# VectorE's order of work in an attention loop, and the loop over batches written out

**Trace summary.** The page is one execution under the profiler, slowest core; times in us unless marked ns, Lnnn a source line. Parts: engine busy times, 40 slices in busy tenths (PEclk is TensorE's granted clock), DMA queues, the critical chain, the costliest instruction groups (busy, mean ns, idle before and its releaser), DMA issues. The chain is left out here.

```text
span 3486.5 us, 57165 instructions
## 1 busy us (share of the span) xinstructions
PE 3214.8 (92%) x17154; PEld 2546.8 (73%) x17154; DVE 2489.2 (71%) x3749; ACT 1950.5 (56%) x3427; POOL 1313.0 (38%) x2153
## 2 busy tenths in 40 slices
PE   8999995899999999999999997859999999999998
PEld 6888883567667776767767675648888878888876
DVE  6767775799899898989999896325555555555544
ACT  2222223788788787878788785314444444444434
POOL 0000000026666666666666666642222222222222
PEclk9999996999999999999999999989999999999999
DMA  6666666456566665656566565236777777777775
GB/s 247 223 228 224 223 227 174 113 139 176 156 164 161 158 168 156 168 153 175 156 164 162 158 167 168 95 99 193 213 207 210 208 210 217 210 206 218 215 247 205
DMA packets 339104, 641.55 MB, mean 184 GB/s; under 512 B 39008, under 2 KB 137888, under 8 KB 335024
## 3 DMA queue, kind: packets, MB, share of 16 engines
q1 hardware_dynamic: 301152, 574.51, 53.8%
q0 software_dynamic: 34112, 47.45, 7.5%
q10 hardware_dynamic: 3600, 16.78, 1.2%
HBM read 422.90 MB, written 215.94 MB: 183 GB/s over the span
## 5 line engine op out<-in xcount | busy, mean ns | idle before, releaser
L987 DVE TENSOR_REDUCE att_neg_max<-att_ps_s 128x1 f32<-128x1024 f32 x512 | 599.9, 1213 | 54.5 <-PE att_ps_s L760 54.3
L877 ACT ACTIVATE sh_plain_room<-att_ps_s,att_neg_max 128x1024 f32<-128x1024 f32 x512 | 570.2, 1115 | 120.0 <-DVE att_neg_max L987 96.8
L760 PE MATMUL att_ps_s<-sh_room 64*128 64x512 f32 x3072 | 439.6, 419 | 73.3 <-ACT sh_plain_room L877 38.7
L1075 POOL DMA_INDIRECT slots<-att_entry,att_slot x384 | 394.6, 1028 | 155.0 <-issue 99.9
L760 PEld LDWEIGHTS att_ps_s<-sh_room 64*128 64x128 f32 x3072 | 285.9, 190 | 184.1 <-issue 143.2
L86 PE MATMUL exp_ps_ab<-sh_room 128*128 128x512 f32 x792 | 322.9, 408 | 13.7 <-DVE exp_z L220 8.6
L923 DVE SCALAR_TENSOR_TENSOR sh_plain_room<-sh_plain_room,att_weight 128x1024 f32<-128x1024 f32 x256 | 326.3, 1275 | 0.0
L716 PE MATMUL att_ps_t<-att_ident,sh_plain_room 128*128 128x128 f32 x2048 | 296.4, 279 | 27.7 <-ACT sh_room L815 18.7
L1598 POOL DMA_INDIRECT total<-exp_ye,exp_rows x64 | 107.4, 1679 | 555.8 <-ACT exp_ye L1467 442.4
L88 PE MATMUL exp_ps_ab<-sh_room 128*128 128x512 f32 x792 | 311.3, 393 | 0.0
L87 PE MATMUL exp_ps_ab<-sh_room 128*128 128x512 f32 x792 | 310.8, 392 | 0.0
(11 more groups left out here) (279 smaller groups left out, 7984.2 us busy)
## 6 DMA issues: line engine op xcount, KB each, us to landing
sh_plain_room<-in_w_t SPq DMA_DIRECT2D x64, 1408.0 KB, 6.3
sh_room<-k_parts SPq DMA_DIRECT2D x260, 256.0 KB, 5.3
sh_room<-v_parts SPq DMA_DIRECT2D x64, 1024.0 KB
sh_room<-q_parts SPq DMA_DIRECT2D x260, 128.0 KB, 4.8
v_parts<-proj_v_out SPq DMA_DIRECT2D x64, 512.0 KB, 3.3
x_parts<-att_x_t SPq DMA_DIRECT2D x64, 512.0 KB, 2.9
sh_plain_room<-in_w_t SPq DMA_DIRECT2D x64, 512.0 KB, 4.3
sh_room<-x_parts SPq DMA_DIRECT2D x15, 2048.0 KB, 12.7
```

The costliest lines, as they stand in the source:

```text
L760: last = nc.tensor.matmul(ps_s[s][:, cols], q_buf[q % 2][rows, q_part, q_cols], k_buf[q % 2][rows, k_part, cols], start=m == 0, stop=m == 2)
L877: nc.scalar.activation(prob[s][i][:], ps_s[s][:], ACT.Exp, bias=neg_max[:, s, i : i + 1], accum_out=total).then_inc(exp_done[s], 1)
L987: nc.vector.tensor_reduce(neg_max[:, s, i : i + 1], ps_s[s][:], AX.X, ALU.max, negate=True).then_inc(max_done[s], 1)
L1075: nc.gpsimd.indirect_dma_start(slots, bass.IndirectOffsetOnAxis(ap=slot[four][:, c : c + 1], axis=0), entry[four][:, c, :], None, bounds_c ...
```

**Timings so far.**

| what | value |
| --- | --- |
| median of 3 runs | 3489.07 us (3482.97 to 3490.59) |
| the profiled execution's own time | 3488.26 us |
| span of the profiled execution | 3486.5 us |
| TensorE busy | 3214.8 us (92% of the span) |
| VectorE busy | 2489.2 us (71%) |
| ScalarE busy | 1950.5 us (56%) |
| GpSimd busy | 1313.0 us (38%) |
| mean granted TensorE clock | 0.978 |
| from 1000 to 1400 us (attention): TensorE, VectorE, ScalarE, GpSimd busy | 377.94, 366.62, 318.87, 254.00 us of 400 |

**Task.**

```python
q = (x @ wq.T).reshape(b, t, NH2, HALF)          # k likewise, then rotary embedding
scores = jnp.einsum('bhtd,bhsd->bhts', q, k) / SCALING
probs = jax.nn.softmax(scores, axis=-1).reshape(b, H, 2, t, t)
diff = probs[:, :, 0] - lam * probs[:, :, 1]
attn = jnp.einsum('bhts,bhsd->bhtd', diff, v)
attn = attn * jax.lax.rsqrt(jnp.mean(attn * attn, axis=-1, keepdims=True) + EPS) * subln_weight
x = layernorm(x + attn.reshape(b, t, e) @ wout.T)
scores = jax.nn.softmax(x @ gate_w.T, axis=-1)
gate_vals, idx = jax.lax.top_k(scores, 6)
fe = idx.reshape(-1)
pos = cumsum(onehot(fe), axis=0)[fe] - 1         # place of a token in its expert's list
buf[fe, pos] = token                             # dropped where pos >= 128
```

**Patch.** In `dve_turns` VectorE's work of a turn is put in another order. The reciprocal of the second softmax's mass stays first; the product that makes the weight comes behind the low part of the split. The layer norm's `bn_stats` moves from the end of piece 1 to piece 2, behind the low part. The sum over `hit_pos` (the position sums) moves from before the reading of the gate's logits to behind the difference. In piece 2 `max_index` (the places of the top values) moves behind the difference. Apart from that the loops over batches 1 to 7 on all five engines are written out, so that the values that semaphores are compared with are constants, and the load of the query and key tiles past the last batch is left out.

```diff
@@ sp_turns
-                    if not isinstance(nb, int) and nq == 0:
-                        nb = nb % BATCH
-                    wait_past(sp, s_done[1], STEPS * b + QT * q)
-                    sp.sem_inc(held, 1)
-                    load_qk(sp, nb, nq)
+                    if nb < BATCH:
+                        wait_past(sp, s_done[1], STEPS * b + QT * q)
+                        sp.sem_inc(held, 1)
+                        load_qk(sp, nb, nq)
@@ dve_turns
                 if live(mode, jl, DIFF):
-                    dve_weight(dve, b, jl)
+                    dve_inverse(dve, b, jl)
                 if live(mode, jl, LOW):
...
                 if piece == 2 and live(mode, jl, OUT):
+                    dve.wait_ge(sum_done, n + 1)
+                    nc.vector.bn_stats(stats[:], summed[:]).then_inc(stats_done, 1)
+                if live(mode, jl, DIFF):
+                    dve_weight(dve, b, jl)
+                if piece == 2 and live(mode, jl, OUT):
                     dve.wait_ge(stats_done, n + 1)
...
                     row_max(dve, b, jl, 0)
                     row_max(dve, b, jl, 1)
-                if piece == 0 and live(mode, jl, SLOT):
-                    dve.wait_ge(hit_pos_done, tile(b, jl, SLOT)[0] + 2)
-                    nc.vector.tensor_reduce(pos_k[:], hit_pos[:], AX.X, ALU.add).then_inc(pos_k_done, 1)
                 if piece == 0 and live(mode, jl, GATE):
                     read_routed(dve, n - 1, live(mode, jl, PLACE))
...
                     nc.vector.max(top_val[:], score_exp[:]).then_inc(route_step, 1)
-                    dve.wait_ge(route_step, ROUTE_STEPS * r + 1)
-                    dve.sem_inc(held, 1)
-                    nc.vector.max_index(top_idx[:], top_val[:], score_exp[:]).then_inc(route_step, 1)
                 if live(mode, jl, DIFF):
...
                     nc.vector.scalar_tensor_tensor(diff[i][:], prob[1][i][:], weight2[:, i : i + 1], prob[0][i][:], ALU.mult, ALU.add).then_inc(diff_done, 1)
+                if piece == 0 and live(mode, jl, SLOT):
+                    dve.wait_ge(hit_pos_done, tile(b, jl, SLOT)[0] + 2)
+                    nc.vector.tensor_reduce(pos_k[:], hit_pos[:], AX.X, ALU.add).then_inc(pos_k_done, 1)
...
                 if piece == 2 and live(mode, jl, ROUTE):
+                    dve.wait_ge(route_step, ROUTE_STEPS * r + 1)
+                    dve.sem_inc(held, 1)
+                    nc.vector.max_index(top_idx[:], top_val[:], score_exp[:]).then_inc(route_step, 1)
                     nc.vector.reciprocal(score_inv[:], score_sum[:]).then_inc(route_step, 1)
...
                     nc.vector.tensor_tensor(summed[:], ps_m[:], x_in[k % 2][:], ALU.add).then_inc(sum_done, 1)
-                    dve.wait_ge(sum_done, n + 1)
-                    nc.vector.bn_stats(stats[:], summed[:]).then_inc(stats_done, 1)
@@ on each of the five engines (GpSimd: range(1, BATCH - 1))
-                with dve.Fori(1, BATCH) as b:
+                for b in range(1, BATCH):
                     dve_turns(dve, b, "steady")
```

More of the change, by code:

```diff
@@ L640, in wait_past @@
         def wait_past(eng, sem, value):
-            if not isinstance(value, int) or value > 0:
+            if value > 0:
                 eng.wait_ge(sem, value)
@@ L948, in dve_turns, with dve_inverse @@
                     dve_front(dve, jl)
+        def dve_inverse(dve, b, jl):
+            i = (jl - DIFF) % 2
+            dve.wait_ge(exp_done[1], STEPS * b + jl - DIFF + 1)
+            nc.vector.reciprocal(mass1_inv[:, i : i + 1], mass1[:, i : i + 1]).then_inc(inv_done, 1)
         def dve_weight(dve, b, jl):
@@ L954, in dve_weight @@
             q, t = (jl - DIFF) // QT % QUADS, (jl - DIFF) % QT
-            dve.wait_ge(exp_done[1], j + 1)
-            nc.vector.reciprocal(mass1_inv[:, i : i + 1], mass1[:, i : i + 1]).then_inc(inv_done, 1)
             dve.wait_ge(inv_done, j + 1)
@@ L1006, in pool_tiles @@
                 n = TILES * b + k
-                early = n if isinstance(b, int) else TILES
                 pool.wait_ge(mv_done, n + 1)
@@ L1015, in pool_tiles @@
                 nc.gpsimd.tensor_tensor(shift[:], neg_mean[:], rstd[:], ALU.mult).then_inc(ln_done, 1)
-                if early >= QT:
+                if n >= QT:
                     pool.wait_ge(scattered[k % QT], SCATTER * (2 * b + (k - QT) // QT + 1))
@@ L1024, in pool_tiles @@
                     pool_norm(pool, n + 1, 0, 0, STEPS * (b + 1) + QT * (HEADS - 1))
-                if early >= 1:
+                if n >= 1:
                     pool_choose(pool, n - 1, (k - 1) % 2)
-                if early >= 2:
+                if n >= 2:
                     pool_scatter(pool, n - 2, k - 2)
-                if early >= 1:
+                if n >= 1:
                     pool_hit_pos(pool, n - 1)
@@ L1096, in _ @@
                 sp_turns(sp, 0, "first")
-                with sp.Fori(1, BATCH) as b:
+                for b in range(1, BATCH):
                     sp_turns(sp, b, "steady")
@@ L1103, in _ @@
                 load_experts(sp)
-                sp.wait_ge(qk_in[0], DMA * LOADS_QK * (BATCH * QUADS // 2 + 1))
+                sp.wait_ge(qk_in[0], DMA * LOADS_QK * BATCH * QUADS // 2)
                 sp.wait_ge(pads_out, 3 * DMA)
@@ L1119, in _ @@
                 pe_turns(pe, 0, "first")
-                with pe.Fori(1, BATCH) as b:
+                for b in range(1, BATCH):
                     pe_turns(pe, b, "steady")
@@ L1130, in _ @@
                 act_turns(act, 0, "first")
-                with act.Fori(1, BATCH) as b:
+                for b in range(1, BATCH):
                     act_turns(act, b, "steady")
@@ L1188, in _ @@
                 pool_tiles(pool, 0, False)
-                with pool.Fori(1, BATCH - 1) as b:
+                for b in range(1, BATCH - 1):
                     pool_tiles(pool, b, False)
```

**Predicted.** In attention no engine alone sets the pace: TensorE and VectorE are above 90% busy, and a ring through GpSimd closes about as fast. 60 us lost and 17 back make 43 us slower: 3532 us, range 3445 to 3570 us.

**After the run.** The kernel needs nearly the same time, 0.33% more.

The changed kernel takes 3497.23 us (median of 8 runs, 3492.34 to 3502.63), the kernel before 3485.51 us in the same comparison (8 runs, 3481.51 to 3492.39). The ratio is 1.0033, with a 95% interval of 1.002 to 1.0046: 11.7 us slower, where 43 us were forecast. The profiled execution took 3493.59 us, with a span of 3491.4 us.

The account below looks back on a forecast made before the run.

Parts of the forecast that it names:

- The loops: At each loop's turn VectorE stood about 2.4 us; seven turns written out give back 17 us.
- no cost of the longer code: Batch 0, already written out, runs at about the loop's pace, so the longer code was expected to cost nothing.
- GpSimd's ring: In attention, later position sums delay GpSimd's chain; 0.6 us vanishes, 0.93 us lengthens each of 64 rounds: 60 us lost.
- the 1.53 us: Reordered VectorE work ends at 1402.54 instead of 1401.01 us, so the position sums and GpSimd's chain come 1.53 us later.
- The sum: Whole kernel: 60 us lost, 17 us back, 43 us slower.
- The earlier gate reading and low part: Reading takes about 0.5 of TensorE's 0.66 us wait, low part helps piece 2's transposes; waits while GpSimd's ring binds.

**Why the forecast had the direction and not the size.**

**The main cause.** The kernel became 11.7 us slower (3485.5 to 3497.2 us) as the sum of two effects that were each measured alone: writing the loops out gives 17.6 us back, and moving the position sums behind the difference costs 29.6 us (with the sums alone put back the changed kernel took 3467.6 us). A round is four turns of attention (pieces 0 to 3), in which GpSimd scatters six entries. The late sums start these six scatters late. The second then begins behind VectorE's difference of piece 1 instead of ahead of it, and stands until that difference is over. In 52 rounds in the middle of attention it took 0.97 to 0.98 us in every one before, always started 0.26 to 0.37 us ahead of the difference; after the change it started behind the difference and took longer in all 52, 1.62 to 1.66 us in 49 of them. From there GpSimd's chain is tied to VectorE's difference, its shift for the layer norm comes late (ScalarE waits 1.0 us in each round, TensorE 0.5 us), and behind the normed tile come TensorE's value products, the next scores, the maxima, and the next difference. The ring closes at 24.2 us for an ordinary round, where other work allowed 23.95 us. The Trainium skill, "SBUF — State Buffer", section "SBUF: two separate sides", says that VectorE and GpSimd share a port pair as an exclusive lock and that one with two SBUF inputs on VectorE contends with a GpSimd instruction that reads SBUF. The difference has two tiles in SBUF as inputs, and this case's traces agree that it and GpSimd's work hold each other up. The page also says that whichever starts first has the pair and the other fully blocks. The traces agree where the difference starts first: the scatter stands until 0.84 us behind its end. They differ where the scatter starts first: the second scatter before and the sixth after ran in 0.97 us beside a difference that started 0.37 and 0.23 us behind them and took its own 1.27 to 1.28 us.

**The loops: right, the last of it by luck.** The forecast took 2.4 us at each turn of the loop from VectorE's idle time and expected 17 us for seven turns and no cost of the longer code. The loops written out alone gave 17.6 us. But the trace before has six turns, not seven (VectorE stands 14.6 us in 6 times in all of attention), and the 56 rounds became 13.6 us shorter, 2.3 us for each. Most of the rest, 3.7 us, is in the expert stage, which the change does not touch.

**GpSimd's ring: right as a ring, wrong in the delay that it carries.** The forecast said that a ring from the position sums through GpSimd's scatter, the norm's shift, the turned tile, the scores and the maxima back to the sums had about 0.6 us of slack, and that 1.53 us of delay would lengthen each round by 0.93 us, 60 us in all. The step that failed is the 1.53 us: it took the durations on GpSimd as fixed, so that sums 1.53 us later make a shift 1.53 us later. Measured from the end of the maxima of piece 0, the shift came only 0.6 us later (14.7 to 14.9 us before in nearly all ordinary rounds, 15.4 us after). The stretch from the sums to the shift is 14.0 us instead of 14.9, since no small step of GpSimd stands beside a difference at its ends (in attention the product for the first slots took 1,075 ns in the mean before and 247 ns after). How long GpSimd takes goes by which of the two engines starts first, and not by the delay, as two runs show: with the sums just ahead of the difference, only 0.33 us behind their old place, the shift again came 15.4 us behind the maxima and the kernel took 3498.2 us, as much as with them 1.5 us late; and 0.4 us of scratch work on GpSimd in the kernel with the sums in the old place cost 42.8 us, more than the work itself. From the shift on, the ring does add up as the forecast had it. In every kernel in which the shift comes at 15.4 us or later, the next maxima end 8.7 to 8.9 us behind it in the ordinary rounds: 15.4 us gives rounds of 24.2 us, 16.1 us gives 24.8 us. Before, the 14.8 us would give some 23.6 us where other work held the round at 23.95, so the slack was 0.3 to 0.4 us and not 0.6. With the loops kept the new order did cost 58.4 us and 0.85 to 1.0 us a round, close to the forecast's 60 us, but that is luck: two held turns, one of GpSimd and one of VectorE, put the shift 1.2 us later against the smaller slack.

**The sum: the step that failed in size.** The forecast added the two terms, 60 lost and 17 back, as if independent. They are not: the order costs 58.4 us with the loops and 28.4 us without them. With the loops VectorE's difference of piece 2 starts 0.28 to 0.44 us behind GpSimd's sixth scatter, stands through it and the next step, and takes 2.67 to 2.84 us in all of 52 rounds; in the changed kernel it starts 0.22 to 0.26 us behind it and takes 1.26 to 1.27 us in all of them. Some hundredths of a microsecond decide over 0.6 us in each round. That this race, and not the loops' instructions, is the difference was shown without any loop: with the search of the top places put back ahead of that difference, which only delays it to 0.66 to 0.69 us behind the scatter, the kernel took 3533.9 us with rounds of 24.8 us.

**The earlier gate reading and low part: right, they turned into waits.** TensorE's wait for the logits fell from 21.2 to 1.3 us in 800 us, and the time did not follow. Even with the sums back, where the second scatter is ahead of the difference again, the other moves bring nothing: 3467.6 us against 3468.8 us for the loops alone. What holds the round at 23.95 us then was not isolated.

**What stays open.** Between the first and the last tile the profiled executions of before and after differ by 6.0 us (56 rounds +0.9, tail +5.1), half of the measured 11.7 us. The rest lies outside the turns that the change touches: 2.1 us between the last tile and the experts, 4.2 us in the expert stage, whose code is unchanged and which took 1147.1 to 1157.4 us in eight traces with no order that follows the experiments, and 7.3 us the other way ahead of the first tile. One profile of each kernel can't say how much of that is chance. The same holds for the 29.6 us of the late sums: between the profiles of the changed kernel and of the one with the sums back, 15.3 us lie in the 56 rounds, where the held scatter is, 5.2 us in the tail, 2.0 us ahead of the experts and 6.7 us in the expert stage. In the tail no difference runs beside the scatters; the four kernels with the sums behind the reading of the logits take 158 to 163 us there and the four others 153 to 156 us, and why was not taken apart.

**What to carry to other kernels.**

Where GpSimd issues DMAs or small steps beside a long VectorE instruction with two operands in SBUF, write down which of the two starts first in each meeting, and by how much: the margin says more than the busy shares, and margins of 0.2 to 0.4 us were turned over here by small changes, even by one that only took the loop's instructions away. Price such a move by the meetings that change their order, and only then add up the ring with the new durations. And when two parts of a change act on the same meetings, their gains and losses don't add; measure each alone before keeping both.

**What the runs showed that I had not expected.**

- A GpSimd scatter (0.97 us alone) that starts behind the difference ends 0.84 to 0.86 us behind its end: it took 1.66, 1.74, 1.94 and 1.99 us in rounds of four of the kernels. Started ahead of the difference it runs in its own time; over 52 rounds of each of the eight traces the short ones started at the latest 0.05 us behind the difference, and the long ones at the earliest 0.08 us behind it.
- The other way round the edge lies at 0.27 to 0.28 us behind the start of the sixth scatter. A difference that starts sooner takes 1.27 us, one that starts later (0.83 us at most in the rounds seen) stands not only until the scatter's end but also through the GpSimd product that starts after it: with the new order and the loops kept, in a round in which the difference took 2.83 us, the product began 0.69 us behind the difference and went first. So the first to start is not always the first served. Nor is the edge the scatter's alone: before the change the difference of piece 1 started up to 0.37 us behind the second scatter, which another scatter follows, and always took 1.27 to 1.28 us. No scatter was seen to hold a difference except where that product follows it; why the product goes first was not isolated.
- The SBUF page of the Trainium skill, section "Who interferes with whom", holds (as inferred) that a `tensor_tensor` on VectorE takes only the read side of the pair, and that the generation of DMA descriptors needs the write side, so that the one does not hold up the other. The traces show GpSimd's indirect DMAs held by another VectorE operation with two inputs in SBUF, the difference; a `tensor_tensor` beside a scatter was not looked at.
- A turn of the loops on five engines cost 2.3 us a time over six turns, about all that VectorE alone stands at it (2.3 to 2.6 us): hardly any of it was hidden behind other work.
- VectorE's difference of piece 3 takes 1.6 us in the changed kernel, where it starts 0.5 us behind a GpSimd product (`att_normed`, 1.04 us), and 2.1 us with the search of the places put back; the maxima behind it end 8.7 to 8.8 us behind the shift in both. So this meeting stands in neither kernel's ring.
